# New issue orders for all five engines of a fused decoder layer

## What was changed

Each engine's list is put in another order, some jobs move over the boundary between two steps, and the lists of the tail and of the last loop are changed too. The functions called are the same, with the same waits. The diff is cut to SyncE's last loops and the lists of ScalarE, VectorE and TensorE; those of GpSimd and of SyncE's steps are reordered likewise.

```diff
--- before.py
+++ after.py
         def order_sp(step):
...
-            for j in range(TAIL[0] - 4, NT):
-                tail(step, j + 4)("fetch"), tail(step, j + 4)("fetch_rows")
+                prepare(3), blanking(step, i - 1), new("split_max"), prepare(4), prepare(5), tile_m1(0, "fetch")
+                tile_m1(0, "fetch_rows"), mid("split_max_x"), prepare_m1(0), tile_m1(1, "fetch")
+                load_later(step, i + 1), pre("load_ctx"), prepare_m1(2), tile_m1(1, "fetch_rows"), prepare_m1(1)
+            for j in range(TAIL[0] - 5, NT):
+                tail(step, j + 5)("fetch"), tail(step, j + 5)("fetch_rows")
             for b in range(0, B + 5):
-                last_of(step, b - 5)("scale_ffn"), last_of(step, b)("gather")
+                last_of(step, b)("gather"), last_of(step, b - 5)("scale_ffn")
...
@@ -361,18 +361,19 @@
                 tile = tiled(step, i)
                 tile_1 = tiled(step, i - 1)
                 prepare = prepared_in(step, i)
-                old("stack_xq"), new("stack_k"), mid("exp", 0), old("split_max_x"), prepare(0), prepare(1)
-                mid("exp", 1), prepare(2), tile_1(1, "finish"), old("exp_x", 0), prepare(3), mid("exp", 2)
-                old("exp_x", 1), old("collect_x"), mid("exp", 3), mid("transpose_ctx"), pre("project_x"), prepare(4)
-                mid("exp", 4), mid("exp", 5), mid("exp", 6), old("transpose_x2"), mid("exp", 7), tile(0, "turn")
-                pre("split_q"), old("route"), mid("collect"), prepare(5), pre("split_k"), tile(1, "turn")
-                mid("stack_context"), old("route_top"), mid("transpose_y"), tile(0, "silu", 0), tile(0, "silu", 1)
-                new("split_max"), mid("transpose_x1"), tile(1, "silu", 0), tile(1, "silu", 1), tile(0, "finish")
-            for j in range(TAIL[0] - 1, NT + 2):
-                tail(step, j)("silu", 0), tail(step, j - 2)("finish"), tail(step, j + 1)("turn")
-                tail(step, j)("silu", 1)
-            for b in range(0, B + 3):
-                last_of(step, b)("mix"), last_of(step, b - 3)("scale_ffn")
+                new("stack_k"), tile_1(0, "finish"), old("stack_xq"), mid("exp", 0), mid("exp", 1)
+                old("split_max_x"), prepare(0), mid("exp", 2), old("exp_x", 0), tile_1(1, "finish"), prepare(1)
+                prepare(2), old("exp_x", 1), prepare(3), mid("exp", 3), old("collect_x"), mid("transpose_ctx")
+                mid("exp", 4), pre("project_x"), mid("exp", 5), prepare(4), mid("exp", 6), old("transpose_x2")
+                mid("exp", 7), prepare(5), pre("split_k"), old("route"), pre("split_q"), tile(0, "turn")
+                mid("collect"), mid("stack_context"), tile(1, "turn"), mid("transpose_y"), old("route_top")
+                tile(0, "silu", 0), new("split_max"), tile(0, "silu", 1), tile(1, "silu", 0), mid("transpose_x1")
+                tile(1, "silu", 1)
+            for j in range(TAIL[0] - 1, NT + 1):
+                tail(step, j)("silu", 0), tail(step, j + 1)("turn"), tail(step, j)("silu", 1)
+                tail(step, j - 1)("finish")
+            for b in range(2, B + 6):
+                last_of(step, b - 6)("scale_ffn"), last_of(step, b - 2)("mix")
 
         def order_dve(step):
             for i in range(-1, STEPS + 2):
@@ -380,39 +381,41 @@
                 tile = tiled(step, i)
                 tile_1 = tiled(step, i - 1)
                 prepare = prepared_in(step, i)
-                new("maximum", 0), prepare(0), prepare(1), new("maximum", 1), prepare(2), prepare(3)
-                tile_1(1, "finish"), new("maximum", 2), new("maximum", 3), old("normalize_x"), old("norm_cross")
-                new("maximum", 4), mid("context"), pre("project_qk"), new("maximum", 5), old("scale_cross")
-                new("maximum", 6), pre("project_v"), mid("split_context"), old("route"), tile(0, "turn")
-                new("maximum", 7), old("route_top"), mid("normalize"), new("split_max"), old("route_weights")
-                mid("project_out"), mid("norm_self"), prepare(4), tile(1, "turn"), prepare(5), mid("scale_self")
-                old("place"), mid("project_q"), mid("split_xq"), pre("stack_q"), old("pick"), tile(0, "finish")
-                mid("maximum_x", 0), mid("maximum_x", 1), mid("split_max_x")
-            for j in range(TAIL[0] - 3, NT):
-                tail(step, j + 1)("silu", 1), tail(step, j)("finish"), tail(step, j + 3)("turn")
-                j == TAIL[0] - 3 and step("weigh")(), tail(step, j + 2)("silu", 0)
-            for b in range(-1, B + 2):
-                last_of(step, b - 1)("norm_ffn"), last_of(step, b + 1)("mix"), last_of(step, b - 2)("shift_ffn")
+                prepare(0), prepare(1), old("maximum_x", 0), old("maximum_x", 1), old("split_max_x")
+                new("maximum", 0), prepare(2), prepare(3), new("maximum", 1), new("maximum", 2), tile_1(1, "finish")
+                new("maximum", 3), old("normalize_x"), old("norm_cross"), new("maximum", 4), old("scale_cross")
+                pre("project_qk"), mid("context"), prepare(5), new("maximum", 5), pre("project_v")
+                mid("split_context"), old("route"), new("maximum", 6), prepare(4), old("route_top"), tile(0, "turn")
+                new("maximum", 7), mid("normalize"), new("split_max"), old("route_weights"), mid("project_out")
+                mid("norm_self"), tile(1, "turn"), mid("scale_self"), old("place"), mid("project_q")
+                mid("split_xq"), tile(0, "finish"), old("pick"), pre("stack_q")
+            for j in range(TAIL[0], NT + 3):
+                tail(step, j - 2)("silu", 0), tail(step, j - 1)("turn"), tail(step, j - 2)("silu", 1)
+                tail(step, j - 3)("finish"), j == TAIL[0] + 1 and step("weigh")()
+            for b in range(-4, B):
+                last_of(step, b + 2)("norm_ffn"), last_of(step, b + 1)("shift_ffn"), last_of(step, b + 4)("mix")
 
         def order_pe(step):
             for i in range(-2, STEPS + 2):
                 coming, next_, pre, new, mid, old, last, gone = aged(step, i)
                 tile = tiled(step, i)
+                tile_1 = tiled(step, i - 1)
                 prepare = prepared_in(step, i)
-                old("split_max_x"), prepare(0), prepare(1), new("maximum", 0), mid("exp", 1), new("maximum", 1)
-                prepare(2), prepare(3), prepare(4), prepare(5), old("exp_x", 0), mid("exp", 2), new("maximum", 2)
-                old("exp_x", 1), old("values_x", 0), mid("exp", 3), old("values_x", 1), new("maximum", 3)
-                mid("transpose_ctx"), old("normalize_x"), pre("project_x"), mid("values", 0), mid("context")
-                new("maximum", 4), mid("exp", 4), pre("project_qk"), mid("exp", 5), new("maximum", 5)
-                mid("values", 1), mid("exp", 6), new("maximum", 6), pre("project_v"), old("transpose_x2")
-                mid("exp", 7), old("route"), new("maximum", 7), tile(0, "turn"), mid("values", 2), mid("values", 3)
-                mid("stack_context"), tile(1, "turn"), mid("normalize"), tile(0, "up", 0), mid("transpose_y")
-                mid("project_out"), new("split_max"), tile(0, "up", 1), old("rank"), tile(1, "up", 0)
-                mid("transpose_x1"), tile(1, "up", 1), mid("project_q"), tile(0, "down"), pre("stack_q")
-                mid("stack_xq"), pre("stack_k"), new("exp", 0), mid("maximum_x", 0), mid("maximum_x", 1)
-                tile(1, "down")
-            for j in range(TAIL[0] - 1, NT + 1):
-                tail(step, j)("up", 0), tail(step, j)("up", 1), tail(step, j + 1)("turn"), tail(step, j - 1)("down")
+                old("maximum_x", 1), mid("exp", 1), old("split_max_x"), mid("exp", 2), prepare(0), prepare(1)
+                tile_1(1, "down"), prepare(2), prepare(3), new("maximum", 1), prepare(4), mid("values", 0)
+                prepare(5), old("exp_x", 0), new("maximum", 2), mid("exp", 3), old("exp_x", 1), new("maximum", 3)
+                old("values_x", 0), old("values_x", 1), mid("transpose_ctx"), mid("exp", 4), old("normalize_x")
+                mid("values", 1), pre("project_x"), new("maximum", 4), mid("exp", 5), mid("context")
+                pre("project_qk"), mid("exp", 6), new("maximum", 5), old("transpose_x2"), pre("project_v")
+                mid("exp", 7), mid("values", 2), new("maximum", 6), old("route"), tile(0, "turn"), mid("values", 3)
+                new("maximum", 7), mid("normalize"), mid("stack_context"), tile(1, "turn"), mid("transpose_y")
+                mid("project_out"), tile(0, "up", 0), new("split_max"), tile(0, "up", 1), tile(1, "up", 0)
+                mid("transpose_x1"), tile(1, "up", 1), old("rank"), mid("project_q"), pre("stack_k")
+                tile(0, "down"), mid("stack_xq"), pre("stack_q"), mid("maximum_x", 0), new("exp", 0)
+                pre("maximum", 0)
+            for j in range(TAIL[0] - 2, NT):
+                tail(step, j + 2)("turn"), tail(step, j)("down"), tail(step, j + 2)("up", 0)
+                tail(step, j + 2)("up", 1)
 
```

(19 more changed lines are left out.)

## The program it belongs to

```python
HEADS, TOPK, E, F_DIM = 16, 2, 8, 512
def attn(q, k, v):              # heads of 8
    return softmax(q @ k.T * 8 ** -0.5) @ v
x = layernorm(x + binlinear(attn(binlinear(x, Wq, bq), binlinear(x, Wk, bk), binlinear(x, Wv, bv)), Wp, bp))
x = layernorm(x + attn(x @ w_q.T + b_q, ctx @ w_k.T + b_k, ctx @ w_v.T + b_v))
probs = softmax(x @ router_w.T)
top_w, top_idx = top_k(probs, TOPK);  top_w = softmax(top_w)
y = (silu(x @ w1[e].T) @ w2[e].T) * expert_scale[e]      # for every expert e
x = layernorm(x + sum of top_w * y over the two experts chosen)
```

## Where the time went without the edit

| | |
|---|---|
| time, median of 3 runs | 967.39 us (965.6 to 968.45) |
| profiled execution, its own time | 964.14 us |
| its span | 961.9 us |
| mean granted clock of TensorE | 0.789 |
| TensorE matmuls busy | 675.7 us (70%) |
| VectorE busy | 608.8 us (63%) |
| ScalarE busy | 488.9 us (51%) |
| GpSimd busy | 344.6 us (36%) |
| chain that ended last | PE 38%, DVE 23%, DMA 11%, issue 10%, POOL 7%, ACT 7% |
| PEclk in 40 slices | `9677787675758797979797979797979685799955` |

### Profiler output for the unedited kernel

The page is one execution under the profiler, slowest core; times in us unless marked ns, Lnnn a source line. Parts: engine busy times, 40 slices in busy tenths (PEclk is TensorE's granted clock), DMA queues, the critical chain, the costliest instruction groups (busy, mean ns, idle before and its releaser), DMA issues.

```text
span 961.9 us, 16964 instructions
## 1 busy us (share of the span) xinstructions
PE 675.7 (70%) x6010; PEld 468.5 (49%) x6010; DVE 608.8 (63%) x1589; ACT 488.9 (51%) x851; POOL 344.6 (36%) x498
## 2 busy tenths in 40 slices
PE   2667768586877787878787878787876765488700
PEld 2434444444444564656464646464644453478700
DVE  4466576574748686868686868676868352754455
ACT  1343545353436565656565656565656352266545
POOL 4112040313213161616161616161615142534554
PEclk9677787675758797979797979797979685799955
DMA  4633011010111322222222232222223131678544
GB/s 130 245 150 116 17 53 56 14 57 14 56 63 56 113 71 103 76 104 78 104 77 104 80 101 77 104 80 101 74 101 111 69 106 67 222 267 282 175 134 137
DMA packets 63938, 99.66 MB, mean 104 GB/s; under 512 B 6280, under 2 KB 54544, under 8 KB 57840
## 3 DMA queue, kind: packets, MB, share of 16 engines
q1 hardware_dynamic: 59312, 89.01, 27.0%
q0 software_dynamic: 4544, 9.58, 2.9%
HBM read 58.79 MB, written 38.99 MB: 102 GB/s over the span
## 4 chain that ended last, share of the span: by engine, by line
PE 38%; DVE 23%; DMA 11%; issue 10%; POOL 7%; ACT 7%; SPq 3%; POOLq 0%; ACTq 0%; DVEq 0%
PE U L1550 6%; PE R L1327 5%; DMA xqT_s<-x_nmT 3%; DVE x L997 3%; PE Y L1341 3%; PE U L1448 3%; DVE key_hit L1130 3%; PE X L1436 3%; PE R L1296 3%; DVE x_nmx L1048 3%; DVE nmx L947 2%; DMA y_dram<-y_rows,xg 2%; DMA probs<-y_dram 2%; ACT probs L769 2%; DMA h_full<-in_L_ffn_w_dram 2%
## 5 line engine op out<-in xcount | busy, mean ns | idle before, releaser
L947 DVE TENSOR_REDUCE nmx<-R 128x4 f32<-128x1024 f32 x128 | 156.3, 1221 | 120.9 <-PE R L1296 120.8
L769 ACT ACTIVATE probs<-R 128x1024 f32<-128x1024 f32 x128 | 131.4, 1027 | 75.6 <-PE R L1327 73.8
L647 POOL TENSOR_TENSOR cross_rs<-cross_ve,minus_half 128x2 f32<-128x2 f32 x16 | 11.6, 723 | 333.0 <-DVE cross_ve L991 333.0
L711 POOL DMA_INDIRECT y_dram<-y_rows,xg x78 | 77.2, 989 | 59.6 <-DVE y_rows L1146 41.6
L1327 PE MATMUL R<-qT_s,kT_s 64*128 64x256 bf16 x512 | 92.6, 310 | 5.1 <-ACT probs L769 4.2
L1296 PE MATMUL R<-kT_s,qT_s 64*128 64x256 bf16 x512 | 73.4, 323 | 14.3 <-DVE nmx L947 14.3
L1327 PEld LDWEIGHTS R<-qT_s,kT_s 64*128 64x128 bf16 x512 | 46.3, 106 | 50.1 <-ACT probs L769 21.1
L1341 PE MATMUL Y<-probs,v_sb 128*32 128x256 f32 x1024 | 68.5, 399 | 0.0
L1525 PE MATMUL R<-xh,wb 128*128 128x256 f32 x248 | 60.8, 313 | 11.0 <-DVE xl L1138 10.3
L1550 PE MATMUL U<-wb,h_hi 128*128 128x256 f32 x248 | 58.1, 373 | 11.0 <-DVE y_rows L1146 10.3
L693 POOL TENSOR_TENSOR h_lo<-h_full,h_hi 128x512 fp32r<-128x512 f32 x46 | 57.2, 1263 | 2.0 <-ACT h_hi L843 1.9
(11 more groups left out here) (242 smaller groups left out, 1687.5 us busy)
## 6 DMA issues: line engine op xcount, KB each, us to landing
wb<-w_table SPq DMA_DIRECT2D x39, 1024.0 KB, 4.9
rows_dram<-blank SPq DMA_DIRECT2D x17, 1088.0 KB, 5.1
w_table<-wb SPq DMA_DIRECT2D x8, 1024.0 KB, 6.1
xg<-rows_dram SPq DMA_DIRECT2D x39, 136.0 KB, 4.7
h_full<-in_L_ffn_w_dram SPq DMA_DIRECT2D x16, 256.0 KB, 4.4
probs<-y_dram SPq DMA_DIRECT2D x32, 128.0 KB, 2.3
x_sb<-in_x_dram SPq DMA_DIRECT2D x16, 128.0 KB, 3.0
out_dram<-x_probs SPq DMA_DIRECT2D x16, 128.0 KB, 1.9
```

The source lines that it names most:

```text
L711: pool.indirect_dma_start(out=y_dram[:, :], out_offset=bass.IndirectOffsetOnAxis(ap=xg[:, j % XSLOT, c, D:D + 1].bitcast(U32), axis=0), in ...
L769: nc.scalar.activation(probs[:, q % 2, 1024 * (n % 2):1024 * (n % 2) + 1024], R[:, 2:4, :].rearrange("p a n -> p (a n)"), ACT.Exp, scale=S ...
L947: nc.vector.tensor_reduce(nmx[:, c, :, 2 * hg:2 * hg + 2], R[:, 0:2, :].rearrange("p a (g s) -> p a g s", g=2), AX.X, ALU.max, negate=True ...
```

## Expected

The prediction saw no engine full and a chain through all engines setting the pace. Its terms summed as 967.4 - 19 - 4 - 7 = 937 us; it predicted 938 us, range 912 to 966 us.

## Timing with the edit

The edit saved 5.2% of the run time.

The kernel with the new orders took 917.74 us (median of 4 runs, 913.93 to 920.0) beside 967.92 us for the kernel before (the three runs shown earlier and a fourth of 974.17 us): a ratio of 0.9476, with a 95% interval of 0.944 to 0.9512. The profiled execution took 913.93 us, with a span of 912.0 us against 961.9 us.

The account below looks back on a forecast made before the run.

Parts of the forecast that it names:

- The second tile's down product leaves the chain in front of the transposed cross maxima: Repeated step, TensorE: the 3.71 us product ahead of the transposed maxima leaves the chain; about a third of it is gained.
- Finish, pick and query evacuation in a row on VectorE count against it: Repeated step: VectorE finishes and picks tiles ahead of the query evacuation that exponentials wait for, so not all 3.7 us count.
- 1.2 us in each of 16 steps, 19 us: Repeated steps: moved product, less VectorE's added wait, plus a little for the clock, saves 1.2 us per step, 19 us.
- A little for a better clock: Repeated steps, TensorE: a better granted clock adds a little, within the 1.2 us per step; no size of its own.
- In the tail of tiles ScalarE's copy y_low comes ahead of a silu: Tail of tiles: the earlier copy saves up to 2.2 us for each of about four loop turns; 4 us counted.
- In the last loop the fetch stood behind an older store, 7 us: Last loop over batches: fetch ahead of store, shift ahead of mix, saves 0.5 us in 14 batches, 7 us.
- The rival, 988 us,: Repeated steps: VectorE's row holds TensorE 2 us longer in 16 steps, less 11 us at the end; slower, chance 0.16.

## Review

### Why the prediction was right on the side and 20 us off in the size

**Main cause.** Two thirds of the gain lie in the ten steps that work on expert tiles: 474.1 us before, 441.3 after. There VectorE had been stopped by GpSimd in front of the cross maxima. In eight of these steps the first tensor_scalar on 8 numbers (key_hit) of the job that picks the next tiles took 2.4 to 2.8 us beside GpSimd's h_lo (the low parts of a tile's hidden values, two operations in a row of 1.26 us each), and 0.22 us when alone; in the new order the longest takes 0.37 us. With the pick alone moved away from h_lo, in the old order, the kernel ran at 0.9717 of the time before and the ten steps took 449.0 us; with only the second tile's down product moved behind the transposed maxima, 0.9848 and 460.3 us; with both (and the fetch ahead of the store in the last loop) 0.9555 and 439.9 us. These two account for all that the whole change gains in those steps. In the kernel with the pick alone moved, the eight steps that had the long key_hit gained 2.8 us each; of the two without it one gained nothing and the last 2.7 us, which stays open. The other gains are 9.7 us in the last loop and, net of a longer start, 7.3 us in the early steps, where no run shows which move brought them.

The Trainium skill, page "SBUF — State Buffer", section "Who interferes with whom", states that tensor_scalar can enter a mode that takes the SBUF ports shared with GpSimd, and that whoever issues first holds them for the whole instruction while the other "fully blocks". The trace agrees in the end time: a long key_hit ended at 555.53 us, where GpSimd's pair of h_lo ended (553.01 + 2.48 us). In the order it does not: in four of the eight long ones the record of key_hit starts 0.2 to 0.3 us ahead of GpSimd's first operation (552.80 us here), and still VectorE waited, until both of GpSimd's were through.

**The second tile's down product leaves the chain in front of the transposed cross maxima, worth about a third of its 3.7 us.** The mechanism was right, and the size too for a step that has two tiles: moved alone it gave 1.4 us per step. But it was counted in 16 steps, and only the ten with tiles gained by it, 13.8 us. It does not vanish. In the new order it stands ahead of the cross scores, and the first of their exponentials starts 6.4 us after x_nmT (ScalarE's copy of the transposed cross maxima, one for each sequence) instead of 4.3 us.

**Finish, pick and query evacuation in a row on VectorE count against it.** This step failed, with its sign wrong. The forecast took the length of this row of work as fixed, and saw in its new place only a further wait. From ScalarE's copy of the cross queries (xqT_s) to x_nmT it was 10.3 us before (552.31 to 562.58) and is 7.1 us after (531.33 to 538.45); with the pick alone moved it was 7.8 us (544.83 to 552.62). The stalled key_hit stood in the very chain of before that was read, 5.4 us ahead of the down product:

```profile
410.13 2.45 DVE key_hit L1130
```

**1.2 us in each of 16 steps, 19 us.** The term was mis-sized, for this reason and by what the early steps gained. The fifteen steps gave 46.8 us, 3.1 us each; 6.6 us of that were given back by a longer start (110.4 us to the first x_nmT instead of 103.9), which the forecast left out. With only the exponentials moved one place ahead the start was as long, 109.9 us. There, as in the new order, an exponential of the next sequence stands ahead of that copy, so a part of the longer start may be work that moved over the cut; no run separates it.

**A little for a better clock.** It came to something only where there are no tiles. There the steps went from 44.3 to 40.7 us and the mean granted clock from 0.69 to 0.79. The old order itself once ran such a step at 0.78, in 42.1 us; so 2.2 us go with the clock and 1.4 us with the order. That split is a comparison of single steps, not a switch, and does not tell whether the clock makes a step short or a step with shorter gaps gets the clock. Six products added in each of two gaps of the old order lifted the clock in only some of the steps: the same 324 matmuls took 40.0 us at 0.88 and 44.1 us at 0.71. In the steps with tiles the clock hardly changed (0.82 or 0.86 before in the eight that had the long key_hit, 0.85 in most after): those at 0.86 took 47.0 to 47.4 us, and after they take 44.4. The Trainium skill, page "TensorE: Matmul & The Clock Gate", section "HAM oscillation — how this bites in real kernels", describes the clock falling back each time that matmuls wait in a loop. The steps without tiles agree: before, TensorE was busy 0.83 us of the 4 us up to 234.4 us, and then ran at 0.50 to 0.52, the lower of its two levels, until 246.4 us.

**In the tail of tiles ScalarE's copy y_low comes ahead of a silu, up to 2.2 us for each turn of the loop through the row fetches, 4 us in all.** This step failed. The copy does come earlier, 0.1 us behind the down product where it was up to 1.7 us, yet the last sixteen copies span 62.3 us against 62.8. Another wait came last. In the chain after, SyncE issues the row fetches just behind the end of a down product, whose weight buffer the fetch of weights in front of them needs:

```profile
837.56 1.90 PE R L1553 x16
...
839.66 0.34 SPq L548
...
840.25 6.03 DMA xg<-rows_dram
...
846.76 1.85 PE R L1553 x16
...
848.82 0.34 SPq L548
```

The old chain went through y_low, y_rows and their store; the new one goes round through the weight buffers at nearly the same pace. That this ring is what holds the tail is read from the chain, and was not tried.

**In the last loop the fetch stood behind an older store, 7 us.** The cause was right and the size somewhat low: the last loop went from 34.3 to 24.6 us, 9.7 us less, and with SyncE's two jobs swapped there and no other list of that loop touched it took 26.2 us. The new orders of VectorE and ScalarE in that loop are left with the other 1.6 us. The forecast's own figures, 2.4 and then 1.6 us for a sequence, allowed 0.8 us each, and it took 0.5; measured were 0.65 in each of the fifteen distances.

**The rival, 988 us,** needed VectorE's row of finish, pick and evacuation to hold TensorE for 2 us longer. It rests on the same failed step: in the new order that row and what follows it are 3.2 us shorter.

### What to carry to other kernels

Look first for instructions that take far longer than their size asks, in the rows that lie on the chain: 2.7 us for 8 numbers, where the same operation takes 0.22 us elsewhere, was a wait for another engine and not work, and a new place in the list removed it. When one engine's list is reordered, ask not only what waits longer but what now runs beside what. To move a producer ahead is not a gain in itself: exponentials one place ahead, with the last value products that use them left in their places, cost 3% here.

### What the runs showed of the hardware that was not expected

- A VectorE tensor_scalar on 1x8 numbers took 0.22 us alone and up to 2.82 us beside GpSimd's tensor_tensor h_lo. The normalization of x (tensor_scalar, 128x128) took 1.30 us beside it and 0.33 us alone; in the steps with tiles the pair took 2.52 us before, both beside h_lo, and 1.62 us after, where only the second was held up. Maxima read from PSUM (tensor_reduce) took 1.22 us in both kernels, also beside h_lo.
- The same sequence of instructions ran in 40.0 us at a granted clock of 0.88 and in 44.1 us at 0.71 in one execution. The order inside a step does not settle which of the two it gets.
